# Chunk attention's values laid out by sixteen GpSimd gathers from DRAM in place of eight on-chip transfers

## The edit

The values by token are stored to a DRAM scratch `v_rows`, one store for each sequence, and GpSimd then issues sixteen indirect gathers, one for each sequence and chunk. Each reads 128 rows of 512 bytes, whose numbers stand in a column of the new input `v_at` (the chunk's 64 rows, twice). GpSimd issues them after its second weight split and before its additions. ScalarE's wait ahead of the bias copy is now for the gathers.

```diff
@@ inputs_and_experts, SyncE
             for i in seqs:
                 e.wait_ge(z["vtok_ready"], i + 1)
-                for half in range(2):
-                    for odd in range(2):
-                        e.dma_start(m["vd"][half * C0:(half + 1) * C0, i, odd:NC0:2, :], m["vtok"][odd * C0:(odd + 1) * C0, i, :, :]
-                                    ).then_inc(z["spread_v"], 16)
+                e.dma_start(m["v_rows"][i * T:(i + 1) * T].rearrange("(n p) d -> p n d", p=P), m["vtok"][:, i]).then_inc(z["v_stored"], 16)
             w2_load(1)
@@ ScalarE, turn 1
-                    e.wait_ge(z["spread_v"], 16 * 4 * NB)
+                    e.wait_ge(m["v_spread"], 16 * NB * NC0)
                     for s in seqs:
                         take_late(m["gate"][:, s * T:(s + 1) * T], "bias", s)
@@ GpSimd
             w1_low(0)
             w1_low(1)
+            e.wait_ge(z["wb_loaded"], 16 * len(SMALL))
+            e.wait_ge(z["v_stored"], 16 * NB)
+            for i in seqs:
+                for c in range(NC0):
+                    e.indirect_dma_start(m["vd"][:, i, c, :], None, m["v_rows"],
+                                         bass.IndirectOffsetOnAxis(ap=m["v_at"][:, i * NC0 + c:i * NC0 + c + 1], axis=0)).then_inc(m["v_spread"], 16)
             for i, (g, x) in enumerate(turns):
@@ inputs
-SMALL = ("lower", "b2e", "b1", "mem", "starts", "headsel", "headsel01", "evenodd")
+SMALL = ("lower", "b2e", "b1", "mem", "starts", "headsel", "headsel01", "evenodd", "v_at")
@@ program
+        m["v_rows"] = nc.dram_tensor("v_rows", (TT * P, D), F32).ap()
+            sb(first, mybir.dt.int32, ("v_at", NB * NC0))
@@ layouts
+    {"v_at": (np.arange(NB * NC0)[None, :] * C0 + np.arange(P)[:, None] % C0).astype(np.int32)}
```

More of the change, by code:

```diff
@@ L221, in inputs_and_experts @@
     with stage(nc, "x_loaded", "wa_loaded", "wb_loaded", "w1_even", "w1_odd", "w2_loaded0", "w2_loaded1", "w2_loaded2", "raw_loaded",
-               "tables_loaded", "var_ready", "rstd_ready", "half_ready", "ksum_ready", "knorm_ready", "spread_v", "dve_chain", "xn_ready",
-               "in_psum", "taken", "late_in_psum", "late_taken", "x_high", "x_low", "kn_ready", "logit_ready", "exp_ready", "cw_ready",
+               "tables_loaded", "var_ready", "rstd_ready", "half_ready", "ksum_ready", "knorm_ready", "dve_chain", "xn_ready",
+               "in_psum", "taken", "late_in_psum", "late_taken", "x_high", "x_low", "kn_ready", "v_stored", "logit_ready", "exp_ready", "cw_ready",
                "sigmoid_ready", "rate_ready", "scan_in_psum", "scan_ready", "vtok_ready", "w1_high", "w1_low", "w_high", "w_low",
@@ L1853, in program @@
     with ExitStack() as ctx:
-        for name in ("out_stored", "late_loaded", "c_scores_done", "c_diff_ready"):
+        for name in ("out_stored", "late_loaded", "c_scores_done", "c_diff_ready", "v_spread"):
             m[name] = ctx.enter_context(nc.semaphore(name))
@@ L1997, in layouts @@
         scale2=rows(scales), scale2r=rows(np.roll(scales, DH2 // 2, -1)))
-    return {k: np.ascontiguousarray(v) for k, v in out.items()} | constants()
+    return {k: np.ascontiguousarray(v) for k, v in out.items()} | constants() | {"v_at": (np.arange(NB * NC0)[None, :] * C0 + np.arange(P)[:, None] % C0).astype(np.int32)}
 def kernel(**inputs):
```

## What the kernel has to compute

```python
def block_0(x):                      # chunk attention with a memory: 16 heads of 8, chunks of C = 64 tokens
    q, k, v = proj(Wq), proj(Wk), proj(Wv)
    k = k / max(norm(k), 1e-12)
    for each chunk i:
        scores = mask(q_i @ k_i.T * scale)
        out_i  = softmax(scores) @ v_i + 0.1 * q_i @ M
        for k_t, v_t in chunk:       # token by token
            M = M - alpha * (M k_t) k_t^T + beta * v_t k_t^T
    return out @ Wo.T

def block_0_experts(x):              # 8 experts, top 2, and a shared one
    cw = normalized top-2 weights of softmax(x @ Wg)
    y  = sum_e cw[:, e] * (silu(x @ W1[e] + b1[e]) @ W2[e] + b2[e])
    return y + 0.1 * (silu(x @ Ws1 + bs1) @ Ws2 + bs2)
# block 1: softmax attention with 16 heads of 64, then two layers of windowed attention and a gated MLP
```

## Where the time went without the edit

| | us |
|---|---|
| median of 3 runs | 604.33 |
| lowest, highest | 601.85, 605.1 |
| span of the profiled execution (slowest core) | 609.1 |
| span of the other cores of it | 594.7 to 607.6 |

### One profiled run, no edit

How to read it: one execution, slowest core, us unless ns; L and a number is a source line. 1 busy time by engine, 2 the same in 40 slices (tenths; PEclk the granted TensorE clock), 3 DMA queues, 4 the chain that set the end, 5 groups by cost and what they waited for, 6 DMA issues and landing times. The chain is left out here.

```text
span 609.1 us, 12897 instructions; the slowest of 8 cores (594.7 to 609.1 us)
## 1 busy us (share of the span) xinstructions
PE 551.3 (91%) x5024; PEld 447.1 (73%) x5024; DVE 470.8 (77%) x873; ACT 352.4 (58%) x838; POOL 238.0 (39%) x162
## 2 busy tenths in 40 slices
PE   8859999999997997689999989888979999989795
PEld 7749999999976666466666767677756777666694
DVE  3999999999816887998888885553888888866334
ACT  4526765656543363647777666644467877757423
POOL 3404365244316542555544450214655554511111
PEclk9767888888888896989999999999999999989898
DMA  7485100000002000100000001100100000000001
GB/s 194 116 262 192 37 2 19 2 2 1 1 1 80 10 3 0 27 19 11 13 15 19 20 19 34 46 1 2 27 19 19 19 19 20 19 2 1 1 1 35
DMA packets 13390, 20.20 MB, mean 33 GB/s; under 512 B 3081, under 2 KB 8594, under 8 KB 13330
## 3 DMA queue, kind: packets, MB, share of 16 engines
q1 hardware_dynamic: 13330, 19.38, 11.6%
HBM read 13.81 MB, written 0.52 MB: 24 GB/s over the span
## 5 line engine op out<-in xcount | busy, mean ns | idle before, releaser
L1411 ACT ACTIVATE early<-bank,nmax 128x512 f32<-128x512 f32 (+3 forms) x128 | 66.2, 525 | 80.8 <-PE bank L1040 43.9
L601 PE MATMUL bank<-w,turned 128*128 128x128 f32 x576 | 84.3, 311 | 0.0
L601 PEld LDWEIGHTS bank<-w,turned 128*128 128x128 f32 x576 | 81.1, 226 | 1.1 <-ACT turned L455 1.0
L455 ACT ACTIVATE turned<-bank,b 128x256 f32<-128x256 f32 x144 | 56.5, 476 | 29.1 <-PE bank L588 29.0
L741 POOL TENSOR_TENSOR work<-work,sint 128x512 f32<-128x512 f32 x28 | 37.2, 1346 | 89.1 <-ACT work L726 86.8
L1555 DVE TENSOR_REDUCE nmax<-bank 128x2 f32<-128x1024 f32 (+1 forms) x64 | 51.2, 821 | 23.8 <-PE bank L1217 23.6
L115 POOL TENSOR_TENSOR nrm<-nrm,minus_half 128x16 f32<-128x16 f32 x16 | 58.8, 3674 | 4.8 <-DVE nrm L750 3.5
L547 POOL TENSOR_TENSOR acc<-acc,ys 128x256 f32<-128x256 f32 x32 | 29.2, 912 | 69.6 <-ACT ys L465 69.5
L588 PE MATMUL bank<-xH,w1H 128*128 128x256 f32 x144 | 47.1, 327 | 1.2 <-POOL w1L L107 1.2
L1511 POOL TENSOR_TENSOR early<-v,rsum 128x512 f32<-128x512 f32 x16 | 27.2, 1700 | 52.2 <-DVE rsum L1562 52.2
L588 PE MATMUL bank<-xL,w1H 128*128 128x256 f32 x144 | 43.6, 303 | 0.0
(11 more groups left out here) (270 smaller groups left out, 1514.7 us busy)
## 6 DMA issues: line engine op xcount, KB each, us to landing
v2s<-v SPq DMA_DIRECT2D x30, 130.0 KB, 2.3
w_raw<-in_w SPq DMA_DIRECT2D x3, 768.0 KB, 8.6
w<-in_w SPq DMA_DIRECT2D x3, 768.0 KB, 9.9
early<-early SPq DMA_DIRECT2D x8, 128.0 KB, 2.8
wqkv_raw<-in_wqkv SPq DMA_DIRECT2D x1, 768.0 KB, 4.2
turned<-in_wqkv SPq DMA_DIRECT2D x1, 768.0 KB, 5.8
x<-in_x SPq DMA_DIRECT2D x2, 256.0 KB, 3.7
woT<-in_woT SPq DMA_DIRECT2D x1, 512.0 KB, 9.4
```

Of the source, the lines that this page charges most:

```text
L455: e.activation(m["hact"][:, i % 2, f, :], m["bank"][:, 2 * (i % 2) + f // 2, (f % 2) * GC:(f % 2 + 1) * GC], ACT.Silu, bias=m["b1"][:, x * ...
L601: ins = e.matmul(m["bank"][:, 4 + i % 2, n * P:(n + 1) * P], m["hact"][:, i % 2, f, n * P:(n + 1) * P], m["w2"][:, x, f, :], start=(f == 0 ...
L1411: ins = e.activation(m["p1"][:, h, KOFF[k]:KOFF[k] + KLEN[k]], m["bank"][:, FS + h, AT[k]:AT[k] + KLEN[k]], ACT.Exp, bias=m["nmax"][:, p % ...
```

## On the chip

The edit cost 0.66% of the run time.

The change takes 607.96 us (median of 5 runs, 606.67 to 609.56) against 604.33 us before (601.85 to 605.1): a ratio of 1.0066, 95% interval 1.0043 to 1.0089. It is slower by two thirds of a per cent.

What follows compares the result with a forecast made beforehand. The prediction took TensorE to bound the expert stage, so a delay at its start moves the end. Gathers and landing put the bias copy 3.6 us later: 604.3 + 3.6 = 608 us, range 602 to 620.

Steps and rivals of the forecast that it cites:

- What a gather costs to issue: On GpSimd: twice SyncE's plain issue of 0.616 us, so 1.23 us a gather and 19.7 us for the sixteen.
- VectorE beside it: Slow case on GpSimd: a gather takes 2 us beside a VectorE that never rests; 16 us late, 620 us.
- The transfers that were dropped: Eight transfers cost SyncE 7.62 us of issuing, which nobody awaits; loads start some 6 us earlier, no gain counted.
- When the last gather lands: Ahead of ScalarE's bias copy: 27.84 + 19.7 + 2.8 = 50.3 us, 3.6 us after 46.70.
- Most of it goes straight through: ScalarE feeds TensorE's next turn, so most of the 3.6 us delay at the bias copy reaches the kernel's end.
- The clock: Expert stage read at a granted clock of 0.81 to 0.86, TensorE busy for all of 60 to 150 us.

## Afterwards

### Why the time was foreseen and half of the reason was not

**The main cause.** Sixteen indirect gathers that GpSimd issues one straight behind the other, from 28.7 to 49.5 us, while TensorE needs ScalarE every 3.2 to 3.7 us. On the four cores of one die (cores 0 to 3 or 4 to 7) such a row brings VectorE, ScalarE and TensorE nearly to a stop from about 44 to 52 us, the standstill: on one chip these cores ended at 604.3 us in the mean, where they had ended at 599.0. On the other die only ScalarE's wait for the last gather acts: 602.2 us, before 599.1. On the same chip, with the core pairs at a slower clock left aside (the others are the full-clock cores), the slowest core ended at 603.0 us before, at 606.7 with the change and at 603.0 with the same sixteen gathers issued one in a turn from about 95 us on and the values in memory of their own. On another chip eight gathers in a row cost nothing (598.0 us in the mean of the cores, before 598.9); with 24 the slowest core ended at 621.7 us, before 602.4.

**That the kernel is slower, and by how much: right.** Forecast were 608 us with a range of 602 to 620; measured were 607.96 us, ratio 1.0066 (1.0043 to 1.0089).

**What a gather costs to issue: right.** The prediction took twice a plain issue of SyncE, 1.23 us; the profile has 1.21 to 1.25 us (0.94 busy and 0.27 to 0.30 between). The Trainium skill ("DMA: Bandwidth & Descriptors", the section on SWDGE, HWDGE and iDMA) says that a program on a GpSimd core writes the descriptors of such a transfer, whereas SyncE's come from dedicated hardware. The trace, which shows no descriptors, has costs that fit it: SyncE's stores take 0.44 us each to issue, the gathers 0.94.

**VectorE beside it.** The prediction feared 2 us a gather beside a VectorE that never rests. Behind the first, with 1.69 us, none took more than 1.13 us on any core. "SBUF — State Buffer" of the Trainium skill warns, where it tells who interferes with whom, that VectorE in a mode that takes the port it shares with GpSimd keeps GpSimd from writing descriptors. By the same section operations on two tensors and reductions have no such mode. Nearly all that VectorE runs beside the gathers here is of these two kinds; the trace shows no such block, and the warning itself isn't put to the test.

**The transfers that were dropped: right.** SyncE issues 0.93 us in their place and no longer 7.62, its next weight load starts at 22.99 us and not at 29.06, and no gain from it shows: with plain loads in place of the gathers the cores ended at 599.9 us in the mean, before 598.9.

**When the last gather lands: sized too small.** The prediction let ScalarE go at 50.3 us; on core 2 it was 52.98. The gathers began at 28.65 and not 27.84 us, mostly because the weight split ended later there; issuing all sixteen took 20.8 us and not 19.7, as the first took 1.69 us; and from the end of the last issue to the copy it was 3.5 us and not 2.8, the landing of the old on-chip transfers. A gather's landing depends on the load: the median was 6.5 us in a memory that carried some 300 GB/s, 2.7 us with the further loads held back behind the gathers, and 2.6 us for gathers issued one in a turn while the memory was idle. So the bias copy moved from 47.5 to 52.6 us on the cores where only this wait acts, by 5.1 us and not 3.6.

**"Most of it goes straight through": wrong for this wait.** Of the 5.1 us only 2.6 were left at the end of the expert stage (179.1 us, before 176.5). A later wait of ScalarE gave part back: for the next block's weights it stood 4.1 us in the mean on the full-clock cores before, and 2.3 us on cores 0 to 3 after. TensorE's idle time around it shrank as well, from 2.8 to 1.0 us in the mean between 60 and 100 us. Core 5 before (busy time from 60 to 100 us in the columns us, PE, PEld, DVE, ACT, POOL, PEclk, DMA share, GB/s; ScalarE's wait) and core 0 after:

```profile
60.00:100.00 40.00, 36.63 (x295) 36.46 (x294) 40.00 (x89) 25.30 (x66) 22.95 (x22) 0.91 0.13 47
ACT wq1H L514 <- DMA w_raw<-in_wv: 4.7, 1, 4.7
```

```profile
60.00:100.00 40.00, 40.00 (x349) 40.00 (x349) 40.00 (x82) 29.50 (x78) 26.45 (x25) 1.00 0.14 48
ACT wq1H L511 <- DMA w_raw<-in_wv: 0.8, 1, 0.8
```

The 2.6 us are loose, as cores and chips differ: with one gather in a turn, and no wait for any of them, the stage ended at 178.4 us in the mean on another chip. The wait does not set the kernel's time either: with the values in memory of their own, so that ScalarE didn't wait for the gathers at all, the slowest full-clock core ended at 607.9 us, with the wait at 606.7, on one chip.

**The step that was missing: the other die.** On the four cores of one die, VectorE, ScalarE and TensorE all but stopped from about 44 to 52 us, at waits that no work in the trace explains: ScalarE took the gate weights six microseconds after TensorE had made them. I read this as semaphores that arrive late. VectorE was busy for 4.8 to 7.1 of the 10 us from 44 to 54 us, where it had been busy for all ten. Their bias copy came at 54.5 us and their stage ended at 182.6 us, 6.1 late; the cores themselves ended at 602.5 us in the mean of that profile, where the six full-clock cores before had ended at 598.0. In four of the five runs of the change the slowest core was one of cores 4 to 7, the die that had the standstill in the profile. Nothing in the prediction foresaw it. That the sum met 607.96 us is luck: the wait was sized too small and passed on too fully, and what sets the time, the standstill, was left out.

**What the standstill hangs on.** It appeared in every profile with sixteen or more gathers in a row (the change on two chips, the same with the values in memory of their own on two, with further loads issued behind the gathers, and with 24 gathers), on all cores of exactly one die, and in none with eight or with one a turn. On each chip it was the same die in every profile, cores 4 to 7 on two of them and cores 0 to 3 on the third. With 24 gathers it lasted until 62 to 66 us. With the further loads moved behind the gathers it was still there, at 56 to 63 GB/s, so a crowded memory at that moment isn't what makes it. VectorE's first gap came when 13 or 14 gathers had been started, on 22 of 24 cores, and between 43.9 and 47.5 us on these; as all rows begin near 28 us, the number of gathers and the time are not told apart.

If it is late semaphores, what holds them back, and why on one die only, is open: no run here shows it, and gaps between gathers of other lengths, or a row at another time, weren't tried. The records of semaphores on that die are also thinner: the trace of the change has 1086 to 1116 records of transfers' semaphores for each core there and 1587 to 1595 on the other die. So the recording may have a part in the picture. The cost shows in the spans of the cores, over all executions, and not only in the records of waits; whether it is there when nothing is recorded isn't shown.

**The clock.** The prediction read the stage from a core at 0.81 and took that for the rule. Six of eight cores ran at 0.91 to 1.00 there and were 12 us ahead of it at the stage's end. TensorE was always busy from 100 to 150 us on those too (50.00 of 50 us), so that a delay at the start counts was sound in part. But from 60 to 100 us, where core 3 had it busy for all 40 us, it was busy for 36.5 to 38.2 on those: a slack of 1.8 to 3.5 us that took up some of the delay, and that the core at 0.81 didn't show.

### What to carry to other kernels

Price a row of gathers by the engine that issues them (1.25 us each here) and by the last landing under the load of that moment (4.4 us from its start here, 2.6 in a quiet memory), and compare it with the time at which the first reader needs them. Issue them one by one between other work where the data isn't needed soon: sixteen in a row cost 3.7 us, the same sixteen one in a turn, later in the stage, nothing. And look at every core before believing a chain of waits: the wait that the slowest core shows can be taken away without any gain when another die has a different one.

### What the runs showed of the hardware

- With a row of sixteen gathers from each of eight cores, engines of one die waited for work that was long done, as if its semaphores came late: gaps of up to 1.4 us between VectorE operations that follow one another, and a wait of ScalarE of 9.2 to 11.1 us. With eight in a row they didn't.
- Neighbouring cores (0 and 1, 2 and 3, 4 and 5, 6 and 7) fall to a granted clock of 0.81 together for a long stretch, mostly the expert stage, while the other pair of their die may stay at full clock. In the profile before, cores 2 and 3 did: their stage ended at 188.2 and 189.1 us, those of the six others at 175.7 to 178.4. Of the kernel before 20 of 80 pairs had a core at a mean clock of 0.93 or less on the two chips of the experiments; what decides it isn't shown.
- After its pause of 4.0 us at the bias copy (52.1 to 56.1 us on core 2 of the change) TensorE restarts at the lower level: the granted clock was 1.00 from 52 to 54 us and 0.52 from 54 to 58 us, about half speed (1.2 of 2.4 GHz).
- A gather of 128 rows of 512 bytes landed after 6.5 us in the median beside loads of some 300 GB/s, and after 2.6 to 2.7 us in a quiet memory.
